# Edge-network kernel: splits of x in pairs, and b2 of the last group added by GpSimd

**Profile.** The page is one execution under the profiler, slowest core; times in us unless marked ns, Lnnn a source line. Parts: engine busy times, 40 slices in busy tenths (PEclk is TensorE's granted clock), DMA queues, the critical chain, the costliest instruction groups (busy, mean ns, idle before and its releaser), DMA issues.

```text
span 998.6 us, 14109 instructions
## 1 busy us (share of the span) xinstructions
PE 942.3 (94%) x4715; PEld 791.9 (79%) x4715; DVE 689.5 (69%) x1310; ACT 660.7 (66%) x1293; POOL 681.7 (68%) x711
## 2 busy tenths in 40 slices
PE   2599999999999999999999999999999999999990
PEld 1478888888888888878888888888888888888880
DVE  5669989989989999865555565565555655555562
ACT  3777787787777777756656656556656655665662
POOL 6657666666666666667777777777777777777653
PEclk9799999999999999999999999999999999999995
DMA  7999989989989989832222323332333333333221
GB/s 234 307 317 299 322 284 334 312 303 318 325 292 320 317 293 318 293 104 69 78 80 86 92 89 91 97 93 94 98 100 97 95 102 95 99 105 100 83 71 47
DMA packets 65828, 181.03 MB, mean 181 GB/s; under 512 B 14517, under 2 KB 22346, under 8 KB 65756
## 3 DMA queue, kind: packets, MB, share of 16 engines
q1 hardware_dynamic: 35560, 109.12, 30.8%
q0 software_dynamic: 28224, 69.34, 23.4%
q10 hardware_dynamic: 1972, 1.68, 0.6%
HBM read 110.91 MB, written 76.94 MB: 188 GB/s over the span
## 4 chain that ended last, share of the span: by engine, by line
PE 90%; DVE 3%; DMA 2%; ACT 2%; issue 1%; POOL 0%; POOLq 0%; ACTq 0%; DVEq 0%
PE l L578 17%; PE l L582 17%; PE l L580 17%; PE l L594 9%; PE l L592 9%; PE l L593 8%; PE turn L568 8%; PE l L610 4%; DMA hold<-in_L_gnn_W_dram 1%; ACT node L438 1%; DVE n_stats L682 1%; DMA node<-in_x_dram 1%; DVE hold L793 0%; DVE xt_lo L701 0%; DMA out_dram<-node 0%
## 5 line engine op out<-in xcount | busy, mean ns | idle before, releaser
L578 PE MATMUL l<-xt_hi,w_hi 128*128 128x512 f32 (+1 forms) x784 | 315.1, 402 | 0.0
L582 PE MATMUL l<-xt_hi,w_lo 128*128 128x512 f32 (+1 forms) x784 | 306.6, 391 | 0.0
L580 PE MATMUL l<-xt_lo,w_hi 128*128 128x512 f32 (+1 forms) x784 | 306.1, 390 | 0.0
L457 ACT ACTIVATE h_hi<-l,b_col 128x512 fp32r<-128x512 f32 x196 | 134.2, 685 | 225.4 <-PE l L582 224.7
L751 DVE TENSOR_TENSOR h_lo<-l,h_hi 128x512 fp32r<-128x512 f32 x196 | 135.3, 690 | 189.6 <-ACT l L458 189.6
L357 POOL DMA_INDIRECT out_dram<-hold,put x196 | 198.3, 1012 | 93.9 <-issue 48.0
L350 POOL DMA_INDIRECT hold<-in_x_dram,take x196 | 191.6, 978 | 57.8 <-issue 49.5
L350 POOL DMA_INDIRECT xj<-in_x_dram,take x196 | 190.9, 974 | 53.6 <-issue 50.9
L438 ACT ACTIVATE node<-node,n_shift,n_rstd 128x256 f32<-128x256 f32 x294 | 155.1, 594 | 46.7 <-DVE n_shift L696 46.7
L701 DVE TENSOR_TENSOR xt_lo<-turn,xt_hi 128x512 fp32r<-128x512 f32 x196 | 133.4, 682 | 57.8 <-ACT xt_hi L452 57.5
L582 PEld LDWEIGHTS l<-xt_hi,w_lo 128*128 128x128 f32 x784 | 148.1, 189 | 31.2
(11 more groups left out here) (76 smaller groups left out, 875.2 us busy)
## 6 DMA issues: line engine op xcount, KB each, us to landing
node<-in_x_dram SPq DMA_DIRECT2D x97, 512.0 KB, 6.2
out_dram<-node SPq DMA_DIRECT2D x97, 512.0 KB, 5.0
same<-same_dram SPq DMA_DIRECT2D x49, 128.0 KB, 3.4
hold<-in_x_dram,take POOLq DMA_INDIRECT x196, 3.0
xj<-in_x_dram,take POOLq DMA_INDIRECT x196, 3.6
out_dram<-hold,put POOLq DMA_INDIRECT x196, 2.4
hold<-in_L_gnn_W_dram ACTq DMA_DIRECT2D x1, 1024.0 KB, 11.7
hold<-in_L_gnn_W_dram ACTq DMA_DIRECT2D x1, 512.0 KB, 16.5
```

The source lines that it names most:

```text
L457: nc.scalar.activation(h_hi[:, c], l1[:, c % 2], ACT.Relu, bias=b1_col[:, c:c + 1])
L578: nc.tensor.matmul(l1[:, c % 2, cut], w1_hi[:, k, cols], xt_hi[:, par, k, cut], start=(k == 0), stop=False)
L580: nc.tensor.matmul(l1[:, c % 2, cut], w1_hi[:, k, cols], xt_lo[:, par, k, cut], start=False, stop=False)
L582: last = nc.tensor.matmul(l1[:, c % 2, cut], w1_lo[:, k, cols], xt_hi[:, par, k, cut], start=False, stop=(k == KC - 1))
```

**Timings so far.**

| what | us |
| --- | --- |
| median of 3 runs (lowest, highest) | 1001.33 (999.68, 1002.09) |
| profiled execution: its time, its span | 1000.45, 998.6 |
| TensorE (PE) busy | 942.3 (94%) |
| VectorE (DVE) busy | 689.5 (69%) |
| ScalarE (ACT) busy | 660.7 (66%) |
| GpSimd (POOL) busy | 681.7 (68%) |
| one addition of b2 by GpSimd (L365) | 2.394 |
| mean granted TensorE clock | 0.982 |

**Reference program.**

```python
x_i = x[tgt]                       # x: 50000 x 256 f32; 25000 edges, sorted by target
x_j = x[src]
feat = concatenate([x_i, x_j - x_i], axis=-1)
h = relu(feat @ W1 + b1)           # W1: 512 x 512
msg = h @ W2 + b2                  # W2: 512 x 256
out = segment_sum(msg, tgt, num_segments=num_nodes)
deg = segment_sum(ones, tgt, num_segments=num_nodes)
return layernorm(x + out / (deg + 1e-08))
```

**Modification.** ScalarE and VectorE split two chunks at the head of quarters one and three, where they split one chunk at the head of every quarter. For the last group GpSimd adds b2 to the gathered rows, as in the fill, and ScalarE no longer adds it in PSUM; the last scans wait for the matmuls of layer two. Six more row pieces are scattered in the steps that also gather, and six fewer in step 47.

```diff
-ROWS_WITH_GATHERS = 168
+ROWS_WITH_GATHERS = 174
...
                 rows = row_parts(u, phase)
-                if phase == "fill" and live(u):
+                if u < FILL_STEPS and live(u) or u == LAST:
                     add_b2(u)
                 if gathers:
                     gather_start(u + 2, par)
...
                 for c in range(HC):
-                    if c == 2 and live(u - 1) and u - 1 >= FILL_STEPS:
+                    if c == 2 and FILL_STEPS <= u - 1 < LAST:
                         add_bias(u - 1, 1 - par)
-                    if live(u + 1) and live(u):
+                    if live(u + 1) and live(u) and c % 2 == 0:
                         split_x(u + 1, 1 - par, c)
+                        split_x(u + 1, 1 - par, c + 1)
                     for blk in blocks[c][:1]:
                         root(before(blk))
...
                 if half == 0:
+                    dve.wait_ge(l2_done, HC * LAST + HC)
                     dve.wait_ge(same_in[0], landed(LAST, 0, 16))
                     wait(dve, turned_back, 2 * LAST)
...
                 for m in range(MC):
-                    dve.wait_ge(biased, MC * (LAST - FILL_STEPS) + m + 1)
                     dve.wait_ge(summed, MC * (LAST - 1 + half) + m + 1)
...
                 if s < FILL_STEPS:
                     dve.wait_ge(residual, s + 1)
+                elif s == LAST:
+                    dve.wait_ge(residual, FILL_STEPS + 1)
...
                     if c == 2 and live(u - 1):
                         segment_sums(u - 1, 1 - par)
-                    if live(u + 1) and live(u):
+                    if live(u + 1) and live(u) and c % 2 == 0:
                         split_x(u + 1, 1 - par, c)
+                        split_x(u + 1, 1 - par, c + 1)
                     for blk in blocks[c][:1]:
                         block_scale(before(blk))
```

**Estimate beforehand.** The prediction took TensorE to bound the kernel, with gains only where it stands idle: 2.3 + 1.7 + 2.8 = 6.8 us, so 1001.3 becomes 994.5 us, range 992.0 to 998.0.

**After the run.** Change in run time: +0.98%.

The changed kernel takes 1011.33 us (1010.52 to 1011.64, 4 runs) against 1001.66 us (999.68 to 1002.09, 4 runs): ratio 1.0098, 95% interval 1.0086 to 1.011. It is about 9.7 us slower, where 6.8 us less was forecast. The span of the profiled execution goes from 998.6 to 1008.7 us, VectorE's busy time falls a little (689.5 to 686.4 us), and no engine has more instructions than before beyond GpSimd's one addition.

What follows compares the result with a forecast made beforehand.

Steps and rivals of the forecast that it cites:

- a reorder can only gain, since it moves work without adding any: Whole kernel: reordering VectorE and ScalarE work gains only where TensorE stands idle; three such places, 6.8 us in sum.
- The strongest way to the other side: Fill: second split delays the relu's low part 0.69 us in 19 steps; 13 us, 1007.6 us; slower given 0.06.
- Step 0: Burst for quarter three: the 2.39 us wait for chunk one's low part goes; 2.3 us counted.
- Step 20: Where the fill ends: the 1.67 us wait for chunk one's low part goes; 1.7 us counted.
- The end: Last scan and last chain up to the scatter start 2.85 us earlier, without waiting for ScalarE; 2.8 us counted.

**Why the prediction was wrong.**

**The main cause of the measured outcome.** The changed kernel was 9.7 us slower because the new order left VectorE idle in the fill. There VectorE and ScalarE hand work to and fro in every quarter: block statistics on VectorE, their root on ScalarE, reciprocal on VectorE, relu on ScalarE, its low part on VectorE. Before the change VectorE's split of x stood between the statistics and the reciprocal in quarters two and four and covered the way to ScalarE and back. The pairing took it out of there, and VectorE stood still instead: from 100 to 400 us its wait for the root grew from 2.9 us in 8 times to 13.9 us in 38, and each wait for the relu in those quarters from 0.34 to 0.70 us. Two steps of the fill have four such quarters: with the means before (0.30 for the split and 0.34 for the relu) they wait 2.56 us, with those after (0.37 and 0.70) 4.28 us, 1.7 us more. Two steps of TensorE's own work take 38.0 us, and two steps of the changed kernel 39.8 us: the loop of VectorE and ScalarE had become longer than TensorE's step. ScalarE shows that it was the loop that set the pace: from 100 to 400 us its relu waited 27.1 us for TensorE before and 0.3 us after, and TensorE's share of the chain that ended last went from 90% to 58%, VectorE's from 3% to 27%. TensorE showed it as a wait of 1.5 us for the scan's sums in every second step. Sixteen steps of the fill took 318.18 us instead of 304.32, 13.86 us lost.

That it is this order, and no other part of the change, four runs show. With the pairing undone and all else kept the kernel took 997.64 us and the sixteen steps 304.32 us. With VectorE alone put back to one split in each quarter, ScalarE still in pairs, it took 996.81 us and the sixteen steps 304.32 us. With pairs in quarters two and four instead, where they fill the gap, it took 998.51 us, the sixteen steps 304.32 us. With the second split only moved behind the relu's low part, quarters two and four still bare, it took 1013.87 us, the sixteen steps 317.95 us. In the first three TensorE has 90% of the chain that ended last, in the fourth 54%. The wait for the relu is no loss by itself: with VectorE alone put back it was 0.67 us each, and ScalarE waited 26.5 us for TensorE.

**The step that failed: that a reorder can only gain, since it moves work without adding any.** It was argued that TensorE, busy for all of a 100 us window of the fill, bounds the kernel, and that a mere change of order on VectorE can therefore only take away TensorE's waits. The bound was read rightly and the slack under it not at all. VectorE was busy for 91% of that window, and most of its remaining 9% (22.6 of 26.2 us from 100 to 400 us) were waits for ScalarE, not idle time that a new order could count on. VectorE's busy time stayed at 17.4 us a step; its waits grew. An order adds no work but can add waits, and here they lengthened the step of the fill by 0.87 us (13.86 / 16), a term that the forecast put at nothing.

The Trainium skill, page "PSUM — Partial Sum Buffer", section "Engine vs sequencer instructions", says that the queues of ScalarE, VectorE and GpSimd are strict FIFO, so that each works its instructions in the order in which they stand. The trace agrees: at 185.22 us in the changed kernel the reciprocal had waited 0.37 us for the root, and nothing behind it in VectorE's order was done in that time.

**The strongest way to the other side was named, with the wrong mechanism.** It was said that the second split could delay the relu's low part by 0.69 us in each step of the fill, for 1007.6 us, and it got little of the chances. The place (the fill) was right. The mechanism was not: with that delay taken away the kernel stayed slow, at 1013.87 us. That its 13 us come close to the 13.86 lost is therefore chance. What cost was not what the split was put in front of, but the place it left.

**Step 0, forecast 2.3 us.** The forecast was that the wait of 2.39 us in the middle of step 0's second burst would go and step 1 begin that much earlier. The wait is gone in the changed kernel, but step 1 begins at 56.47 instead of 57.87 us, only 1.4 us earlier. Ahead of step 1 TensorE waits for the degrees that VectorE copies out, and this wait grew from 2.23 to 3.21 us: it took 1.0 us back, a term that the sum did not have. The sizes are those of single profiles. From that burst to step 1 the two kernels that split in pairs in step 0 on both engines at the head of quarters one and three, the changed kernel and the one with pairs outside steps 1 to 19 alone, took 14.57 and 14.97 us; before it took 15.95, and 16.95 with the pairing undone.

**Step 20, forecast 1.7 us.** The forecast was that the wait of 1.67 us inside the burst would go. With pairs in step 0 and from step 20 on only, it was gone, a wait of 0.22 us behind the burst was left, and the stretch from that burst to the sums' transposes fell from 9.62 to 8.21 us: 1.41 us. In the changed kernel new waits for VectorE, of 1.26 us ahead of the same burst and of 0.36 us behind it, took the gain back: from the sums' transposes in step 19 to those in step 20 it took 21.32 us against 20.94.

**The end, forecast 2.8 us.** Right, in mechanism and size. In the changed kernel the last scan began 0.18 us after the start of VectorE's instruction before it (987.49 against 987.31), without the 2.85 us for ScalarE's bias, and the stretch between the last two sets of the sums' transposes fell from 10.10 to 7.27 us. The addition by GpSimd ran there at 975.29 for 2.43 us, just ahead of a wait of that engine of 6.69 us. With the pairing undone, b2 by GpSimd and the moved rows brought the kernel from 1001.17 to 997.64 us, 3.5 us. How much of the 3.5 us the moved rows make was not tried by itself.

**The sum.** In the two profiles 1.03 us were gained up to the sums' transposes in step 3, 13.86 lost in the sixteen steps from there to step 19, 0.41 lost from there to step 48, most of it at step 20, and 3.15 gained from step 48 to the end: 13.86 + 0.41 - 1.03 - 3.15 = 10.09 us, the difference of the two spans (998.6 and 1008.7 us). The medians differ by 9.7 us.

**What to carry to other kernels.**

When an instruction is moved on an engine that trades work with another in a loop, look at what it covered where it stood: the instruction behind it may have been waiting for an answer all along, and that wait does not show in the trace as long as the gap is filled. A feeding engine at 91% busy with short waits for one partner in each turn of its loop need not have 9% to spare. Which engine sets the pace shows in what the partner waits for: as long as ScalarE's relu waited for TensorE (27.1 us of 300 before, 26.5 with VectorE alone put back) the fill kept TensorE's step, and with 0.3 us it did not. Where only some stages have the gain, make the change there: pairs in step 0 and from step 20 on alone took 996.17 us, though this can't be told apart from the 996.81 us with VectorE alone put back.

**What was not expected of the hardware.**

A wait of TensorE that the profile gives as 1.5 us cost about 1.73 us (13.86 / 8). The stretch ahead of the transposes that waited, from the burst to them, took 9.35 us (143.73 to 153.08) instead of 7.69, which is 1.66 us more, or 0.16 more than the wait. The records of matmuls overlap: just before the wait each is 0.39 us long and the next starts 0.23 us after it, so the wait, counted from the end of the last record, leaves out 0.16 us of the stall. The eight transposes that waited and the six matmuls behind them took 2.33 us to the next burst (153.08 to 155.41) instead of 2.26 (152.38 to 154.64 before), the other 0.07 us. The eight stalls left the granted clock at 1.00 in every window read from 100 to 400 us.
